# A decoder block: masks and sums of a top-k attention moved between engines, sums over batches done by matmuls, a convolution with its operands swapped, row fetches spread out

## What was changed

- Top-k stage: the mask is added to the scores in PSUM by four matmuls with one row of ones, so the sum in SBUF is gone; MAX8, the first MATCH_REPLACE8 and ACT's Exp read PSUM. The sum of the chosen exponentials comes from ACT, which takes Exp of the 32 chosen scores of each head with an accumulated output. The statistics of X are taken at the end of the stage before (`flow_attention`), and the text mask is applied by ACT as a scale. P, the sums and the maxima have two buffers, V three. The new scores of the next batch may be written once ACT and the first replacement round have read the old ones.
- Convolution: the data of a channel (128x32) are the weights, its Toeplitz matrix moves, and four channels lie beside each other on the output's partitions; the result is copied by ACT, transposed back by PE and copied by DVE.
- Attention over batches: the key bias is a matmul of one row; DVE multiplies and reduces keys of two batches and four queries at a time, straight from PSUM; values weighted by the softmax are written by DVE in chunks of 8 batches, and PE adds the batches up with identity matmuls of 256 columns. GpSimd only fetches rows there, all at once.
- Expert stages: DVE computes the row sources ahead of the block owners, the offsets and the weight copies, and casts `place` behind them. Wkv stage: 8 rows are fetched first, then groups of 4 behind the work. SyncE loads the next stage's weights only after the first rows have come.

```diff
+                if has(w):
+
+                    at(dve, finished, w)
+                    if w >= 2:
+                        at(dve, mean_var3, w - 2)
+                    dve.bn_stats(st3[w % 2][:], tile(X, w)).then_inc(stats3, 1)
...
+                if has(w):
+                    at(dve, stats3, w)
+                    dve.bn_aggr(core.x_mv[:, w, :], st3[w % 2][:]).then_inc(mean_var3, 1)
...
-            for n in range(first, last_step):
+            for n in range(first, last_step + 1):
                 step(n)
+            dve.wait_ge(mean_var3, nb)
...
         def _(sp):
+            core.wait_rows(sp, 0)
             core.load_following(sp)
...
         def _(pool):
-            core.fetch_rows(pool, range(3 * GR))
-            pool.wait_ge(q_ready, 1)
-            for g in range(B // GR):
-                pool.wait_ge(kv_ready, g + 1)
-                for j in BY_POOL:
-                    if g:
-
-                        pool.wait_ge(summed, OWN * (g - 1) + j + 1)
-                    pool.tensor_tensor(score_products[j][:], heads(kv[:, g * GR:(g + 1) * GR, 0:D]), query(j, GR), ALU.mult).then_inc(pool_product, 1)
-                core.fetch_rows(pool, range((g + 3) * GR, min(B, (g + 4) * GR)))
-            for i, j in enumerate(BY_POOL):
-                pool.wait_ge(exps, i + 1)
-                pool.tensor_tensor(value_products[i + 1][:], values, weights(j), ALU.mult).then_inc(pool_product, 1)
+            core.fetch_rows(pool, range(B))
...
-                    pe.wait_ge(kv_ready, g - 1)
+                    pe.wait_ge(product, 2 * (g - 1))
+                pe.matmul(kp[g % 2][:], core.ones[0:1, :], brow[0:1, 1, :].unsqueeze(1).to_broadcast([1, GR, D]), start=True, stop=False,
...
                 for b in range(GR):
-                    last = pe.matmul(kvp[g % 2][:, b, :], xT[g % 2][:, b * T:(b + 1) * T],
-                                     w[:, 1:3, :].rearrange("e a d -> e (a d)"), start=True, stop=True)
-                last.then_inc(kv_psum, 1)
+                    last = pe.matmul(kp[g % 2][:, b, :], xT[g % 2][:, b * T:(b + 1) * T], w[:, 1, :], start=False, stop=True,
+                                     skip_group_check=True)
+                last.then_inc(k_psum, 1)
...
+            for half in range(2):
+                for c in range(CHUNKS):
+                    n = half * CHUNKS + c
+                    pe.wait_ge(weighed, 2 * (n + 1))
+                    for b in range(CHUNK):
+                        last = pe.matmul(op[:, 2 * half:2 * half + 2, :], core.ident[:], weighted[n % VL][:, b, :, :],
+                                         start=c == 0 and b == 0, stop=c == CHUNKS - 1 and b == CHUNK - 1)
+                    last.then_inc(added, 1)
...
+            for g in range(GROUPS):
+                dve.wait_ge(k_psum, g + 1)
+                for two in range(2):
...
+                    keys = kp[g % 2][:, 2 * two:2 * two + 2, :].unsqueeze(2).to_broadcast([T, 2, OWN, D])
+                    dve.tensor_tensor(products[two][:], keys, q[:].unsqueeze(1).to_broadcast([T, 2, OWN, D]), ALU.mult).then_inc(product, 1)
+                for two in range(2):
+                    dve.wait_ge(product, 2 * g + two + 1)
+                    first = g * GR + 2 * two
+                    dve.tensor_reduce(S[:, :, :, first:first + 2].rearrange("t q h b -> t b (q h)"),
+                                      products[two][:].rearrange("t b q (h d) -> t b (q h) d", d=Dh), AX.X, ALU.add).then_inc(summed, 1)
...
+                        dve.wait_ge(added, n - VL + 1)
+                    chunk = slice(c * CHUNK, (c + 1) * CHUNK)
+                    for j in range(2):
+                        dve.tensor_tensor(weighted[n % VL][:, :, j, :].rearrange("t b (h d) -> t b h d", h=H),
+                                          v[:, chunk, :].rearrange("t b (h d) -> t b h d", h=H),
+                                          S[:, 2 * half + j, :, chunk].rearrange("t h b -> t b h").unsqueeze(3).to_broadcast([T, CHUNK, H, Dh]),
+                                          ALU.mult).then_inc(weighed, 1)
+                dve.tensor_reduce(pair(zs, half), pair(S, half), AX.X, ALU.add).then_inc(step, 1)
+                links[0] += 1
             dve.wait_ge(step, links[0])
...
-            links[0] += 1
+            dve.wait_ge(R.index_psum, 1)
+            link(dve.tensor_scalar(found[:], sums[:, 0:BLOCKS], float(B), -float(B), ALU.mult, ALU.add))
+            link(dve.tensor_tensor(found[:], found[:], sums[:, BLOCKS:2 * BLOCKS], ALU.add))
+            dve.tensor_scalar(source[:], found[:], 0.0, None, ALU.max).then_inc(R.source_ready, 1)
...
-            core.fetch_rows(pool, range(B))
+            core.fetch_rows(pool, range(2 * GR))
+            if core.pending is not None:
+                for g in (2, 3):
+                    pool.wait_ge(S_.x_psum, g - 1)
+                    core.fetch_rows(pool, range(g * GR, (g + 1) * GR))
...
+                core.fetch_rows(pool, range((g + 4) * GR, min(B, (g + 5) * GR)))
...
+                        at(pe, R.exp_ready, f - 1, H)
+                        pe.wait_ge(R.taken, (f - 1) * ROUNDS * H + H)
+                    for h in range(H):
+                        one = slice(h * Dh, h * Dh + 1)
+                        pe.matmul(scores[:, h, :], core.ones[one, :], vbias[one, f * TC:(f + 1) * TC], start=True, stop=False)
                     for h in range(H):
                         rows = slice(h * Dh, (h + 1) * Dh)
-                        last = pe.matmul(scores[:, h, :], qT[rows, :], kT[rows, :], start=True, stop=True)
+                        last = pe.matmul(scores[:, h, :], qT[rows, :], kT[rows, :], start=False, stop=True)
                     last.then_inc(R.scores_psum, 1)
...
+                    act.activation(film[:], film_ps[:, 0:2 * D], ACT.Identity, scale=tmask[:, e:e + 1]).then_inc(R.film_ready, 1)
...
-                        act.activation(ex[:, h, :], S[:, h, :], ACT.Exp, bias=nmx[:, h:h + 1], scale=scale).then_inc(R.exp_ready, 1)
...
+                        act.activation(ex[:, h, :], scores[:, h, :], ACT.Exp, bias=nmx[n % 2][:, h:h + 1], scale=scale).then_inc(R.exp_ready, 1)
...
+                    for h in range(H):
+
+                        act.wait_ge(R.sorted_, (n * ROUNDS + ROUNDS - 1) * H + h + 1)
+                        if n >= 1:
+                            at(act, R.sum_ready, n - 1, H)
+                        act.activation(chosen_ex[:, h], m8[n % 2][:, :, h, :], ACT.Exp, bias=nmx[n % 2][:, h:h + 1], scale=scale,
+                                       accum_out=sm[n % 2][:, h:h + 1]).then_inc(R.sum_ready, 1)
...
                     at(dve, R.scores_psum, n)
-                    vb = vbias[:, n * TC:(n + 1) * TC]
-                    dve.tensor_tensor(S[:], scores, vb.unsqueeze(1).to_broadcast([T, H, TC]), ALU.add).then_inc(R.scores_ready, 1)
-                    at(dve, R.scores_ready, n)
-                    chosen(0)
...
+                def reciprocal():
+
+                    at(dve, R.sum_ready, d, H)
+                    dve.reciprocal(rz[d % 2][:], sm[d % 2][:]).then_inc(R.recip_ready, 1)
...
-                    if output:
-                        at(dve, R.normed, d)
-                    dve.bn_stats(st[:], tile(X, n)).then_inc(R.stats, 1)
-                    at(dve, R.kept, n)
-                    dve.tensor_reduce(sm[:], P[:], AX.X, ALU.add).then_inc(R.sum_ready, 1)
-                    at(dve, R.stats, n)
-                    dve.bn_aggr(mv[:], st[:]).then_inc(R.mean_var, 1)
-                    at(dve, R.sum_ready, n)
-                    dve.reciprocal(rz[:], sm[:]).then_inc(R.recip_ready, 1)
-                    at(dve, R.mean_var, n)
-                    dve.tensor_scalar(ve[:], mv[:, 1:2], LN_EPS, None, ALU.add).then_inc(R.var_eps, 1)
-
-                    at(dve, R.recip_ready, n)
-                    dve.tensor_scalar(rz[:], rz[:], 1.0 / H, tmask[:, n:n + 1], ALU.mult, ALU.mult).then_inc(R.rz_ready, 1)
-            steps(step)(dve)
+                    if n >= 2:
...
-    LANES4 = 4
-    ps = [s.psum(f"ps{k}", [T, CH, B]) for k in range(LANES4)]
-    y_psum, y_stored = s.sem("y_psum"), s.sem("y_stored")
+    CH = 16
+    CHUNKS = D // CH
+    BUF = 4
+    by_batch = s.lanes("by_batch", [128, CH // 4, T])
+    ps = [s.psum(f"ps{k}", [128, CH // 4, T]) for k in range(BUF)]
+    turned_ps = [s.psum(f"turned_ps{k}", [T, CH // 4, 4, B]) for k in range(BUF)]
...
-                for k in range(c * CH, (c + 1) * CH):
-                    last = pe.matmul(ps[c % LANES4][:, k % CH, :], toeplitz[:, k, :], Yd[:, k, :], start=True, stop=True)
+            def convolve(c):
+                if c >= BUF:
+
+                    pe.wait_ge(y_read, c - BUF + 1)
+                for i in range(CH):
+                    d = c * CH + i
+                    last = pe.matmul(ps[c % BUF][i % 4 * B:(i % 4 + 1) * B, i // 4, :], Yd[:, d, :], toeplitz[:, d, :], start=True, stop=True)
...
+            def turn(c):
```

(144 more changed lines are left out.)

224 lines of the change are left out of this document (110 added, 114 removed).

## What the kernel has to compute

```python
x = _layernorm(x + _L0_xattn_ref(x, ctx_768, ...))
# in it: scores = q k^T * scale + key mask; only the 32 largest of 120 keep their softmax weight;
# mean over 4 heads -> FiLM -> y; then s4d(y): a causal convolution over time, one kernel for each of 128 channels
x = _layernorm(x + _L0_ffn_ref(x, ...))      # one of 8 experts for each token
x = _layernorm(x + _L1_attn_ref(x, ...))     # wkv recurrence
...
x = _layernorm(x + _L2_attn_ref(x, ...))
def _L2_attn_ref(x, in_proj_weight, in_proj_bias, gamma, ...):   # attention over the axis of batches (s = 32), 16 heads of 8
    qkv = (jnp.einsum('sbe,fe->sbf', x, in_proj_weight) + in_proj_bias) * gamma
    scores = jnp.einsum('bsd,btd->bst', q, k)          # causal over s
    out = jnp.einsum('bst,btd->bsd', softmax(scores), v)
```

## Baseline

| | us |
|---|---|
| time before, median of 3 (2287.65 to 2297.78) | 2293.54 |
| the profiled execution, its own time | 2301.59 |
| its span on the slowest core, core 5 | 2299.9 |
| top-k stage, first to last of its matmuls | 315 to 641 |
| convolution, its matmuls and copies | 643 to 699 |
| attention over batches, first to last of its work | 1729 to 1875 |

### Its profile

One profiled execution on the slowest core, in us unless ns is written; L12 is line 12 of the kernel. 1 busy time (PEld: TensorE's weight loads), 2 busy tenths in 40 slices (PEclk: granted clock), 3 DMA queues, 4 the chain that ended last, 5 costly groups with the idle time before them and its releaser, 6 DMA issues. The chain is left out here.

```text
span 2299.9 us, 34920 instructions; the slowest of 8 cores (2240.0 to 2299.9 us)
## 1 busy us (share of the span) xinstructions
PE 1541.1 (67%) x11980; PEld 1214.5 (53%) x11980; DVE 1370.7 (60%) x4717; ACT 729.1 (32%) x1895; POOL 808.3 (35%) x1117
## 2 busy tenths in 40 slices
PE   5989947777695763935538788774593125767668
PEld 4777734554484553922226666654592114646446
DVE  2577779999914644738963444446384964343342
ACT  2445533333303311623223333233370004322342
POOL 1699836666614423550121111111447510020200
PEclk9999956555657655977656777765795557878779
DMA  3000022200030044320002000009531001002000
GB/s 77 2 2 2 5 53 55 54 6 6 3 104 1 0 34 29 49 68 4 0 8 91 5 5 5 6 2 74 75 66 53 5 8 55 30 20 91 1 1 6
DMA packets 90240, 66.65 MB, mean 29 GB/s; under 512 B 28088, under 2 KB 84016, under 8 KB 89808
## 3 DMA queue, kind: packets, MB, share of 16 engines
q1 hardware_dynamic: 82016, 51.63, 12.4%
q0 software_dynamic: 5168, 11.91, 2.8%
q10 hardware_dynamic: 2880, 0.86, 0.2%
HBM read 52.55 MB, written 11.83 MB: 28 GB/s over the span
## 5 line engine op out<-in xcount | busy, mean ns | idle before, releaser
L439 POOL TENSOR_TENSOR L1x_ss<-L1x_ss,neghalf 128x2 f32<-128x2 f32 x32 | 22.6, 706 | 244.1 <-DVE L1x_ss L803 244.1
L3128 DVE MATCH_REPLACE8 topk_W<-topk_m,topk_W 128x120 f32<-128x120 f32 x384 | 98.4, 268 | 0.0
L1266 DVE TENSOR_REDUCE L0self_mpad<-L0self_bank 128x8 f32<-128x1024 f32 x64 | 75.4, 1219 | 30.4 <-PE L0self_bank L1095 30.4
L486 PE MATMUL L1x_bank<-L1x_q,L1x_k 32*120 32x128 f32 x1024 | 84.0, 313 | 0.0
L3125 DVE MAX8 topk_m<-topk_W 128x8 f32<-128x120 f32 x384 | 79.8, 271 | 0.0
L852 DVE COPY L1x_k<-L1x_bank 128x480 f32<-128x480 f32 x32 | 21.0, 657 | 98.0 <-PE L1x_bank L577 98.0
L1203 ACT ACTIVATE L0self_PT<-L0self_bank 128x1024 f32<-128x1024 f32 x64 | 65.5, 1024 | 42.7 <-PE L0self_bank L1110 42.7
L486 PEld LDWEIGHTS L1x_bank<-L1x_q,L1x_k 32*120 32x120 f32 x1024 | 70.5, 207 | 11.9 <-issue 7.6
L1110 PE MATMUL L0self_bank<-L0self_mT,L0self_sel 32*128 32x128 f32 x1024 | 75.9, 287 | 0.8 <-DVE L0self_mT L1281 0.4
L1110 PEld LDWEIGHTS L0self_bank<-L0self_mT,L0self_sel 32*128 32x128 f32 x1024 | 63.5, 190 | 14.2 <-DVE L0self_mT L1281 6.5
L3057 PE MATMUL topk_bank<-topk_wf,topk_cT 128*128 128x512 f32 x64 | 62.6, 1079 | 11.7 <-ACT topk_cT L3093 11.7
(11 more groups left out here) (839 smaller groups left out, 4953.5 us busy)
## 6 DMA issues: line engine op xcount, KB each, us to landing
toeplitz<-s4d_kernel SPq DMA_DIRECT2D x8, 1024.0 KB, 8.0
L2experts_table<-in_L_experts SPq DMA_DIRECT2D x8, 514.5 KB, 9.5
L3experts_table<-in_L_experts SPq DMA_DIRECT2D x8, 514.5 KB, 8.7
L0ffn_W<-in_L_experts_w SPq DMA_DIRECT2D x1, 4096.0 KB
L1ffn_W<-in_L_experts_w SPq DMA_DIRECT2D x1, 4096.0 KB
L0ffn_finished<-L0ffn_z SPq DMA_DIRECT2D x9, 256.0 KB
L1ffn_finished<-L1ffn_z SPq DMA_DIRECT2D x9, 256.0 KB
L0ffn_rows<-X SPq DMA_DIRECT2D x1, 2048.0 KB, 30.1
```

The lines of the kernel that those rows point to most:

```text
L486: last = pe.matmul(scores[0:K, j, c * T:(c + 1) * T], k4[rows, c, :], q4[rows, c, :], start=True, stop=True)
L1266: dve.tensor_reduce(mpad[half][:, own, 0:4], scores[:, own, :].rearrange("t j (c k) -> t j c k", k=T), AX.X, ALU.max).then_inc(max_ready[h ...
L3128: dve.match_replace(W[:, h, :], m8[:, q, h, :], src[:, h, :], TAKEN).then_inc(R.taken, 1)
```

## Forecast, written ahead of the run

Each touched stage has its own limit, so gains were summed by stage: 10 + 30 + 37 + 10 + 5 - 3 = 89 us, giving 2204 us. Range 2145 to 2250 us; faster 0.94, same 0.03, slower 0.03.

## Measured

New time over old: 0.968, so faster.

The changed kernel takes 2220.6 us (median, 2209.8 to 2244.7) against 2290.6 us in the same session; the ratio is 0.968, 95% interval 0.962 to 0.973. The forecast was 2204 us, in a range of 2145 to 2250. Medians are over all runs of a kernel; ratios and their intervals leave out runs in which one die or both were some per cent longer at a lower granted clock.

The account below looks back on a forecast made before the run.

Parts of the forecast that it names:

- Top-k: Top-k stage: VectorE sets the pace at 262 of 266 us, PE close behind; a gain of 10 us was counted.
- between both limits: Top-k period: between VectorE's and PE's limits, mostly PE-bound; PE some 10.4 us a batch at the low clock level.
- Convolution: Convolution stage: 256 weight loads at 54.8 us become 256 swapped instructions at 0.04 to 0.08 us, about 25 us; gain 30.
- Attention over batches: Attention over batches: GpSimd's score products leave, 22 us sooner; identity sums on PE at mostly full clock, 15 more.
- Spread fetches in the wkv stage: Row fetches spread out: a gain of 5 us, given without a reason.
- Expert stages: Two expert stages: row sources come about 5 us sooner, and GpSimd waited for just that; gain 10 us.
- Added statistics: Statistics added to a stage that PE bounds: a cost of 3 us.

## Looking back

### Why the prediction was right in direction and total, and wrong on top-k

The kernel went from 2290.6 to 2220.6 us; 2204 was forecast. The main causes of the gain, shown by putting parts back: the swapped convolution (39 us of its stage; with the old one back the kernel took about 40 us more, 34 of them in this stage and the one behind it), the attention over batches reworked (25 us on the die that ends last, 44 on the other; with the old one back about 35 us more), and the row fetches of the wkv stage spread out (23 us on the die that ends last). The top-k stage took back 12.5. That the total came out within 20 us is partly luck: top-k (22 us too much), the attention (12) and the expert stages (9) were overrated, the wkv fetches (18) and the convolution (9) underrated.

- **Top-k: a gain of 10 us was forecast, a loss of 12.5 came.** The step that failed is the period set "between both limits", PE's work at its granted clock and VectorE's program. VectorE's share was right: its busy time in 266 us fell from 262 to 208 us. PE's side was counted as matmuls plus four hops to ACT of 0.45 us, with the mask matmuls 0.7 us more: 10.4 us a batch at a granted clock of 0.50 and less at the full one. At 0.50 a batch took 10.77 us (9.73 before), and the clock did not rise (0.57 on the mean, 0.58 before). What was left out is that Exp now reads the scores in PSUM, that there is one such buffer, and that Exp stood in ACT's program behind the copies of q, k and V. So ACT's 1.13 us of Exp entered the ring of PE and ACT, and PE idled 1.74 us a batch ahead of the mask matmuls. With nothing but Exp moved ahead of those copies the stage took 302 us instead of 358 (9.55 us a batch at 0.50) and the kernel 2163 us. The order of one engine's instructions, and not the operations chosen, made the stage a loss.
- **Convolution: 30 us forecast, 39 measured.** The term was too small: an instruction of the swapped form cost 0.039 to 0.044 us (11.3/256) at a granted clock of 0.86, the low end of the forecast 0.04 to 0.08; the old form ran at 0.50. The forecast named the narrower weight loads alone; neighbours on other column groups, which it did not name, are worth 10 us of the 39. With four neighbours on one column group an instruction cost 0.080 us and the stage took 27.4 us instead of 17.3. How the other 29 us divide between the form and the clock stays open. The Trainium skill, "TensorEngine Tiling (Array Packing)", section "Performance Considerations", recommends this swap for 32 columns of streamed data and calls it 4x column tiling. The factor that the order of channels alone made here was 2.0.
- **Attention over batches: 37 us forecast; 25 on the die that ends last, 44 on the other.** The identity sums took 30 us at a clock of 0.86, against 31 at full clock in the forecast. The step that failed was to take 32 fetches at once as free. On four cores PE, ACT and DVE then came almost to a stop: ACT sat idle for 26 to 30 us and DVE for 19 to 25, on the other four neither did. With the fetches spread out that stop went away, but the pacing cost the other four cores about 15 us, and the kernel's time did not change beyond its interval.
- **Spread fetches in the wkv stage: 5 us forecast, 23 came on the die that ends last.** The kernel before had the same stop there, 18.5 us of idle time before one matmul on core 5, and 5 us were put down without looking at why PE was idle. With the fetches put back at once the stop returned (18.3 us) and the stage took 182 to 186 us on four cores instead of 161 to 163.
- **Expert stages: 10 us forecast; the first gained 6.7 us in the median over the cores and about 1 on the die that ends last, the second nothing.** GpSimd had its row sources 4.4 us sooner in the first expert stage (41.7 us of waiting against 46.1). In the second stage GpSimd waits for the rows' way to DRAM (37 to 48 us, on seven cores before and on all eight after), so sooner sources are worth nothing there. The forecast had put one stage's wait down for both.
- **Added statistics: a loss of 3 us forecast, none measured** (292.8 and 292.5 us).

With these sizes on the die that ends last: 39 + 25 + 23 + 1 - 12.5 - 1.6 (the FiLM stage) = 74 us, against 70 measured between the medians.

### To carry to other kernels

When an operation moves from an SBUF copy to reading PSUM directly, its reader joins the ring that frees the buffer: follow the ring through every engine's program order before counting the saved pass, and place the reader as early in its engine's program as its inputs allow. Matmuls that stream only 32 columns were worth swapping here, with neighbours in different column groups. A burst of indirect fetches was not free for the other engines here: look for idle time that no engine explains, on PE, ACT and DVE, on every core and both dies.

### What was not expected of the hardware

With 32 indirect row fetches issued back to back (1.22 us apart), the engines of one die came almost to a stop: 10 to 19 us before one matmul of PE in the wkv stage, or as a trickle. From the timeline of the changed kernel, core 1, in the attention over batches:

```profile
1688.83 0.27 PE L1454 MATMUL L2self_vp<-L2self_w,L2self_xT 128*128 128x128 f32 x1 [0.52 <-issue]
1691.74 0.27 PE L1454 MATMUL L2self_vp<-L2self_w,L2self_xT 128*128 128x128 f32 x1 [2.64 <-issue]
1694.65 0.37 PE L1454 MATMUL L2self_vp<-L2self_w,L2self_xT 128*128 128x128 f32 x1 [2.65 <-issue]
...
1707.12 2.36 DVE L1524 TENSOR_TENSOR L2self_products<-L2self_kp,L2self_q 128x1024 f32<-128x1024 f32 x2 [24.06 <-remote]
```

A matmul every 2.9 us, with a weight load between two of them; and DVE starts 18.9 us after the matmuls that it waits for have ended in the profile (at 1688.20). "remote" means that a semaphore came and no instruction of this core ended then. The stop of the wkv stage in the kernel before, core 5:

```profile
1017.16 0.60 PE L2392 MATMUL wkv_x_ps<-ident,X 128*128 128x128 f32 x4
1035.59 0.60 ACT L2437 ACTIVATE wkv_xT<-wkv_x_ps 128x512 f32<-128x512 f32 x1 [11.24 <-remote]
1036.24 2.07 PE L2403 MATMUL wkv_k_ps<-wkv_xT,wkv_now_k 128*128 128x512 f32 x2 [18.49 <-issue]
```

Here "issue" misleads: in the program PE waits for ACT's copy, and starts 0.05 us behind it. It is ACT that starts 17.8 us after the transposes that it copies have ended. With the old convolution put back, no idle time of PE on core 6 was put down to issue in the attention over batches, but 26 us of ACT and 20 of DVE to "remote", and its stage took 125.5 us against 129 to 132 on its neighbours.

The stop struck the cores of one die at a time, each time the die whose L0 expert stage had been the longer: cores 0 to 3 in the profiled execution of the changed kernel, 4 to 7 in that of the kernel before and in the run with the wkv fetches at once. That the burst causes it is shown by spreading it and by putting it back. What it holds up inside stays open; the two late starts shown wait for results of PE, so PE's ends may be later than the profile models them, or its semaphores late. What picks the die stays open too.
